# Feed-forward hidden layer: the rounded high part of GELU's output made by a VectorE copy instead of a second ScalarE activation

## The edit

`gelu` on ScalarE makes only the full-precision h. `h_split` on VectorE first copies h to the rounded high part, waits for that copy by a new semaphore, and then subtracts as before. ScalarE's wait for the previous group's last down tile, which guards the high part, goes away; VectorE has that wait already.

```diff
-        self.h_ready = sem("h_ready")
+        self.h_rounded, self.h_ready = sem("h_rounded"), sem("h_ready")
...
             bank, full, free, k = self.work("up", g, f)
-            bias = self.c.col(self.b1, f)
             act.wait_ge(full, k + 1)
-            if g and f == 0:
-                self.filled(act, "down", g - 1, 3)
-            act.activation(self.h_parts[0][:, f, :], bank[:, :], self.func, bias=bias, scale=1.0)
             if n >= 3:
                 act.wait_ge(self.h_ready, n - 2)
-            act.activation(self.h[:, n % 3, :], bank[:, :], self.func, bias=bias, scale=1.0).then_inc(free, 1)
+            act.activation(self.h[:, n % 3, :], bank[:, :], self.func, bias=self.c.col(self.b1, f), scale=1.0)\
+                .then_inc(free, 1)
...
             if g and f == 0:
                 self.filled(dve, "down", g - 1, 3)
+            dve.tensor_copy(high, full).then_inc(self.h_rounded, 1)
+            dve.wait_ge(self.h_rounded, n + 1)
             dve.tensor_tensor(out=low, in0=full, in1=high.bitcast(F32), op=ALU.subtract).then_inc(self.h_ready, 1)
```

## The program it belongs to

```python
# layer 1 and 3: tanh GELU, layer 2: exact GELU; H = 256, FF = 4 * H
h = gelu(n @ w1 + b1)        # (2048, 256) @ (256, 1024)
x = x + h @ w2 + b2          # (2048, 1024) @ (1024, 256)
```

## Where the time went without the edit

| what | value |
|---|---|
| median of 3 runs | 2394.9 us (2392.34 to 2397.92) |
| profiled execution: its time / its span | 2392.34 us / 2390.6 us |
| busy: PE, DVE, ACT, POOL | 92%, 61%, 55%, 29% |
| mean granted clock of TensorE | 0.973 |
| GELU to the high part, L1778, ACT | 96 x 690 ns |
| GELU in full, L1781, ACT | 96 x 683 ns |
| subtraction, L1821, DVE | 96, 677 / 693 / 4991 ns (least, median, most) |
| PE waits for L1821 | 6.0 us in 3 waits, the longest 4.3 us, in the second token group of layer 1 |
| granted clock from 680 to 720 us | 0.91 |

### Its profile

How to read it: one execution, slowest core, us unless ns; L and a number is a source line. 1 busy time by engine, 2 the same in 40 slices (tenths; PEclk the granted TensorE clock), 3 DMA queues, 4 the chain that set the end, 5 groups by cost and what they waited for, 6 DMA issues and landing times. The chain is left out here.

```text
span 2390.6 us, 49371 instructions
## 1 busy us (share of the span) xinstructions
PE 2199.2 (92%) x18720; PEld 1815.7 (76%) x18720; DVE 1464.7 (61%) x2824; ACT 1314.9 (55%) x3809; POOL 697.8 (29%) x664
## 2 busy tenths in 40 slices
PE   5999978999878799999999999999998889999979
PEld 3666646877767688888888888888886776776668
DVE  4788743444463566666666666666666337999953
ACT  3777743454543454444445544444444439999953
POOL 4443302101170533020111503030101406677740
PEclk9999988999989899999999999999999899999989
DMA  3000001000010101010100001010000210000000
GB/s 123 20 15 11 2 1 54 2 2 2 2 36 22 61 17 45 1 36 10 30 16 10 28 19 36 3 34 1 1 1 36 71 50 7 2 2 2 2 9 28
DMA packets 33671, 50.70 MB, mean 21 GB/s; under 512 B 2592, under 2 KB 22048, under 8 KB 32416
## 3 DMA queue, kind: packets, MB, share of 16 engines
q1 hardware_dynamic: 33440, 47.53, 6.4%
HBM read 45.43 MB, written 2.10 MB: 20 GB/s over the span
## 5 line engine op out<-in xcount | busy, mean ns | idle before, releaser
L605 ACT ACTIVATE l_probs<-l_s_psum,l_neg_max 128x129 f32<-128x129 f32 x512 | 181.5, 367 | 266.6 <-DVE l_neg_max L656 266.6
L678 DVE TENSOR_TENSOR x<-x,l_o_psum 128x512 f32<-128x512 f32 x256 | 176.0, 688 | 187.7 <-PE l_o_psum L559 186.1
L2310 ACT ACTIVATE l_probs<-l_probs,l_neg_max 128x128 f32<-128x128 f32 x512 | 210.7, 531 | 0.0
L445 POOL TENSOR_TENSOR l_head_w_high<-l_head_raw,one 128x768 fp32r<-128x768 f32 x32 | 47.2, 1476 | 516.1 <-PE l_o_psum L559 516.0
L590 ACT ACTIVATE l_KT<-l_k_psum,cols 128x512 f32<-128x512 f32 x128 | 88.2, 689 | 198.5 <-PE l_k_psum L122 198.5
L1159 DVE TENSOR_REDUCE l_neg_max<-l_psum 128x2 f32<-128x512 f32 x256 | 164.7, 683 | 47.6 <-PE l_psum L955 47.5
L2141 POOL TENSOR_TENSOR l_probs<-l_probs,l_mask_add 128x512 f32<-128x512 f32 x128 | 162.1, 1288 | 85.1 <-DVE l_probs L2367 85.1
L559 PE MATMUL l_o_psum<-l_head_w_high,l_context_low 128*128 128x256 f32 x512 | 155.5, 304 | 8.6 <-DVE l_context_low L661 8.6
L1094 ACT ACTIVATE l_PT<-l_psum 128x512 f32<-128x512 f32 x256 | 132.1, 603 | 55.3 <-PE l_psum L983 52.7
L661 DVE SCALAR_TENSOR_TENSOR l_context_low<-l_c_psum,cols,l_context_high 128x512 fp32r<-128x512 f32 x128 | 95.8, 749 | 106.2 <-ACT l_context_high L597 105.4
L1666 DVE TENSOR_REDUCE l_neg_max<-l_psum 128x2 f32<-128x512 f32 x128 | 84.7, 687 | 117.7 <-PE l_psum L1480 117.7
(11 more groups left out here) (279 smaller groups left out, 6650.0 us busy)
## 6 DMA issues: line engine op xcount, KB each, us to landing
l_head_raw<-in_l_heads SPq DMA_DIRECT2D x32, 384.0 KB, 3.0
l_w<-in_l_w SPq DMA_DIRECT2D x4, 1024.0 KB, 8.4
l_ctx_in<-in_ctx_T SPq DMA_DIRECT2D x16, 256.0 KB, 5.3
l_value_raw<-in_l_values SPq DMA_DIRECT2D x8, 512.0 KB, 3.5
l_value_rows<-in_l_rows SPq DMA_DIRECT2D x8, 512.0 KB, 5.1
l_x_in<-in_x_T SPq DMA_DIRECT2D x16, 128.0 KB, 2.2
l_x_in<-in_ctx_T SPq DMA_DIRECT2D x16, 128.0 KB, 2.5
values<-in_l_w SPq DMA_DIRECT2D x2, 1024.0 KB, 5.9
```

Of the source, the lines that this page charges most:

```text
L605: last = act.activation(probs[:, i, :], scores[:, i // 2, i % 2, :], ACT.Exp, bias=neg_max[:, i:i + 1], scale=1.0, accum_out=den[:, i:i + 1])
L678: dve.tensor_tensor(out=x, in0=x, in1=o_bank[:, :], op=ALU.add).then_inc(o_free, 1)
L2310: last = act.activation(p, p, ACT.Exp, bias=neg_max[:, s % SCORES3, m:m + 1], scale=1.0, accum_out=den[:, u % 2, 4 * r + m:4 * r + m + 1])
```

## A guess before measuring

TensorE was taken to set the pace, except in each stage's first token group, where VectorE becomes slower; 3 x 6 = 18 us of TensorE idle plus 1 us each for the clock made 21 us, so 2416 us, range 2404 to 2427.

## Measured

The edit cost 0.9% of the run time.

The kernel became slower: 2418.4 us (median of 4 runs, 2414.56 to 2421.39) against 2395.8 us for the kernel before (4 runs), a ratio of 1.009 with a 95% interval of 1.0073 to 1.0107. All 15 executions of the kernel after that are on record lie between 2412.5 and 2424.3 us, with a median of 2417.9 us. The forecast was 2416 us.

The account below looks back on a forecast made before the run.

Parts of the forecast that it names:

- No gain from the freed ScalarE: Outside each stage's first token group, TensorE sets the pace at about 1.37 us per hidden tile; gain near zero.
- The time per tile under collision: In each stage's first token group, copy plus subtraction take about 3.1 us beside weight splits, 2.0 beside bias additions.
- the opposite outcome that the forecast named: First groups: VectorE's pair fits between GpSimd instructions at 1.1 us per tile, giving about 2389 us; chance of faster 0.03.
- 6 us for each stage: In each stage's first token group, late low parts leave TensorE idle about 6 us, 18 us over three stages.
- 1 us for the clock: Around TensorE's waits in each stage's first token group, a granted clock below 1 adds 1 us per stage.
- The context split of layer 1: In the first stage, the delay pushes VectorE work into GpSimd's long context splits; 6 us taken there too.

## Review

### Why the prediction was right, and which of its steps missed

**Main cause.** The change added a copy on VectorE to each hidden tile, and VectorE's copy and subtraction, both on data in SBUF, each wait out one instruction of GpSimd as long as GpSimd works. That is so in the first token group of each feed-forward stage, where GpSimd splits weights and adds biases without a pause. There the two take 3.1 and then 2.0 us per hidden tile, undisturbed 1.06, and TensorE needs only 1.36; so the last of eight low parts comes 6.3 us late (25.1 instead of 18.8 us into layer 3's stage), and TensorE, which takes them tile by tile, waits and then works at a lower clock for some microseconds. With the change in the first groups alone the kernel lost 18.9 us, with the change in the other groups alone 2.9 us, and with the change kept and only GpSimd's bias additions moved out of the way in two of the three layers, the loss fell from 22.6 to 6.5 us; what stayed lies mostly in layer 1, which was left as it was. The same hold without the change gained 2.5 us at most.

**No gain from the freed ScalarE: right.** The forecast said that outside the first groups TensorE sets the pace and has no wait that ScalarE could shorten. With the change in the other three groups only, the stages of layers 2 and 3 took 93.8 and 95.4 us, against 93.9 and 95.5 us before. ScalarE's 54 us of work less went into its idle time.

**The time per tile under collision: right.** 3.1 us per tile beside the weight splits and 2.0 us beside the bias additions had been read from the copies and subtractions that split the tokens beside the same GpSimd work; the new ones took 1.52 + 1.67 and 0.96 + 1.11 us. The Trainium skill, page SBUF — State Buffer, section "SBUF: two separate sides", says that VectorE and GpSimd share a pair of ports as an exclusive lock held for the whole instruction, which a VectorE operation needs in a two-port mode or, against a GpSimd operation that reads SBUF, with two SBUF inputs. The trace agrees: a copy of 0.42 us takes 0.96 us beside additions that follow each other every 0.70 us when GpSimd is alone, and 3.82 us beside one of GpSimd's 2048-column instructions, in the kernel that has the change in groups 1 to 3 only. With that the opposite outcome that the forecast named, a pair that slips in at 1.1 us per tile, is out.

**6 us for each stage: right; 1 us for the clock: too small.** The stages lost 7.2, 8.4 and 8.2 us, against 7 forecast for each. Of that, 6.2 us in each are the late low parts, by the start of TensorE's first matmul with the eighth tile. The forecast came to its 6 us from a delay of 6.5 us less a slack of 0.5 us; the trace has a delay of 6.3 us, and before the change the eighth low part had been ready only 0.25 us before TensorE began with it (2308.99 and 2309.24). The clock cost more than the 1 us allowed: from there until the matmuls again started every 0.12 us, TensorE lost another 1.3, 2.3 and 2.0 us. In layer 3 TensorE's matmuls started every 0.21 us instead of 0.12 for about 4 us after the last wait, at a granted clock of 0.51, and some 21 of them at 0.09 us more make 2 us. In layer 2 the granted clock was 0.67 and 0.82 in the two stretches of 10 us where it was 1.00 before. With the bias additions of layers 2 and 3 held back the waits went, but for one of 0.5 us in layer 3, and the clock was 1.00 in layer 2 in the ten microseconds from 1888 us on. The Trainium skill, page TensorE: Matmul & The Clock Gate, section "Part 1: The HAM clock gate (the "warmup" mystery)", ties the clock to how busy the array has lately been; the trace agrees as far as it goes: the fall comes in the middle of the waits, and not where they are gone.

**The context split of layer 1: the size was right by luck, the way to it wrong.** The forecast took 6 us because the delay would push VectorE's work into GpSimd's long context split. The delay did the reverse. All of layer 1's loss came in group 0 (7.5 us); group 1 took 29.5 us instead of 29.7. Starting 7.5 us later, it met only the last two of the four long instructions, one with a copy (3.22 us) and one with a subtraction (4.98 us), where before three subtractions had been held up (4.50, 4.08 and 4.99 us). Two effects in group 1 cancelled. With the change in group 0 alone the late start shortened group 1 to 24.8 us, by 4.9 us; with the change in the other groups alone group 1 ran into the split on time, its copies collided, and layer 1 lost 4.6 us.

### What to carry to other kernels

Before work is moved to VectorE, look at what GpSimd does in the same stretch: in this kernel a copy or a two-input subtraction on SBUF operands cost there about as much as the GpSimd instruction beside it or somewhat more, so one more instruction costs that, not its own duration. Judge the move by the stretch in which the receiving engine is worst off, as a mean busy share of 61% hid eight tiles at 2 to 3 us against TensorE's 1.36. If the move is wanted all the same, shift the other engine's work that is not needed yet; one wait in front of 16 bias additions, in two stages, brought back 16 us. That did not make the move worth while here: with it the kernel took 2401.7 us, the kernel before 2395.2 us, and with the same wait 2392.7 us.

### What the runs showed of the hardware

VectorE and GpSimd took turns, one instruction each, and both were slowed: beside VectorE the 16 bias additions took 15.3 to 16.1 us, alone 11.2 us. In layer 3 of the kernel after, each instruction ends 0.3 to 0.6 us after the one of the other engine that began before it:

```profile
2327.39 0.92 POOL L1795 TENSOR_TENSOR x<-x,rows 128x256 f32<-128x256 f32 x1
2327.74 1.12 DVE L1820 TENSOR_TENSOR l_mlp_h_low<-l_mlp_h,l_mlp_h_high 128x512 fp32r<-128x512 f32 x1
2328.27 1.19 POOL L1795 TENSOR_TENSOR x<-x,rows 128x256 f32<-128x256 f32 x1
2328.78 0.96 DVE L1818 CAST l_mlp_h_high<-l_mlp_h 128x512 fp32r<-128x512 f32 x1
```

Not every VectorE instruction is held up. In the kernel before, the addition of a PSUM tile to x, which has one input in SBUF and one in PSUM, took its usual 0.42 us in the midst of a context split of 3.59 us:

```profile
693.41 3.59 POOL L2487 TENSOR_TENSOR ctx_high<-ctx_raw,one 128x2048 fp32r<-128x2048 f32 x1
...
694.04 0.42 DVE L1829 TENSOR_TENSOR x<-x,l_mlp_psum 128x256 f32<-128x256 f32 x1 [2.46 <-PE l_mlp_psum L122]
```

TensorE's clock fell also without a long wait: in layer 3 it waited up to 1.4 us at a time with three matmuls (0.6 us) between, the first of these waits ended at 2333.06, and from 2337.06 on its matmuls were at the lower level. The last wait ended at 2339.06, and at 2343.6 the matmuls came back to 0.12 us.

Such waits cost more than the profile books as idle. In the first token groups of the three stages the waits for the low part grew from 0.6 to 14.6 us, while TensorE fell back 3 x 6.2 = 18.6 us up to the eighth tile. Part of the gap is that a wait is counted from the modelled end of the last matmul, 0.28 us after its start, while without a wait the next one would start after 0.12 us; part is matmuls at the lower level between the waits. After the last wait the matmuls at the lower level cost another 5.6 us in the three stages together.
